# A fused adapter and quantised-MLP kernel: VectorE, ScalarE and GpSimd take their calls in another order, TensorE keeps its own, and two of its waits are narrowed

### What is the reference?

```python
def _fake_quant_lastdim(x):
    s = jnp.maximum(jnp.max(jnp.abs(x), axis=-1, keepdims=True) / 127.0, 1e-08)
    return jnp.clip(jnp.round(x / s), -127.0, 127.0) * s

def _dyn_quant_linear(x, w, b):
    return jnp.einsum('bti,oi->bto', _fake_quant_lastdim(x), _fake_quant_lastdim(w)) + b

def _L0_cond_ref(x, language_ids, W, Wr, A, B):
    base = jnp.einsum('btd,od->bto', x, W)
    logits = jnp.einsum('btd,ed->bte', x, Wr) + one_hot(language_ids) * 5.0
    topw, topi = jax.lax.top_k(logits, 2)
    weights = jax.nn.softmax(topw, axis=-1)
    gates = jnp.sum(jax.nn.one_hot(topi, 8) * weights[..., None], axis=-2)
    h = jnp.einsum('btd,erd->bter', x, A)
    return base + 2.0 * jnp.einsum('bter,bte,eor->bto', h, gates, B)

def _L0_ffn_ref(y, gamma, beta, w1, b1, w3, b3):
    h = _layernorm(y, gamma, beta)
    h = _dyn_quant_linear(h, w1, b1)
    h = jax.nn.gelu(h, approximate=False)
    return _dyn_quant_linear(h, w3, b3)

out = x + _L0_ffn_ref(_L0_cond_ref(x, itok, W, Wr, A, B), gamma, beta, w1, b1, w3, b3)
```

### Which lines change?

Nothing is computed in another way and no instruction is added or dropped. The three lists of VectorE, ScalarE and GpSimd are put into another order; SyncE's and TensorE's lists stay (a loop over `transpose_W` is written out). Two waits of TensorE are narrowed: `base(1)` waits for the two, three or four parts of W that its chunk reads and the bank that it overwrites, where it waited for all four at its start; `product(0,3)` waits for three halves of integer weights and `product(1,3)` for four, where both waited for four. The semaphore of the weights' maxima becomes one for each weight, so that the two may be interleaved.

```diff
@@ -327,44 +328,47 @@
                 nc.gpsimd.tensor_tensor(ln[:, s, :], beta_b[:], ln[:, s, :], ALU.subtract).then_inc(beta_added, 1)
 
 
-            for t in range(0, 4):
-                router_sum(t)
+            router_sum(0)
+            router_sum(1)
+            router_sum(2)
+            router_sum(3)
+            gate_h(0)
             add_b3(0)
-            gate_h(0)
-            for t in range(1, 4):
-                add_b3(t)
+            add_b3(1)
+            rstd_of(0)
+            add_beta(0)
+            rstd_of(1)
             router_sum(4)
-            add_b3(4)
-            rstd_of(0)
             router_sum(5)
-            rstd_of(1)
-            add_beta(0)
             router_sum(6)
+            add_beta(1)
             router_sum(7)
-            add_beta(1)
-            add_b3(5)
-            add_b3(6)
             rstd_of(2)
             gate_h(1)
             add_beta(2)
+            add_b3(2)
             rstd_of(3)
+            add_beta(3)
             add_b1(0)
-            add_beta(3)
-            add_b3(7)
+            add_b3(3)
+            add_b3(4)
             rstd_of(4)
             add_b1(1)
+            add_b3(5)
             add_b1(2)
             rstd_of(5)
             add_b1(3)
+            add_b3(6)
             rstd_of(6)
             times_row(0)
             add_x(0)
+            add_b3(7)
             rstd_of(7)
             times_row(1)
             add_x(1)
             times_row(2)
+            add_x(2)
             times_row(3)
-            add_x(2)
             add_x(3)
 
 
@@ -485,71 +489,74 @@
             high_x(0)
             high_router()
             high_x(1)
+            router_part(0)
             high_x(2)
-            router_part(0)
             high_x(3)
             router_part(1)
-            for c in range(0, 3):
-                high_W(c)
+            high_W(0)
             router_part(2)
+            high_W(1)
+            high_W(2)
             router_part(3)
+            high_x(4)
             high_W(3)
             exponential(0)
-            high_x(4)
+            high_B()
             high_x(5)
-            high_B()
             high_x(6)
             high_h(0)
             round_weight(0, 0)
+            round_weight(0, 1)
+            high_x(7)
+            round_weight(0, 2)
+            round_weight(0, 3)
+            centre(0)
             router_part(4)
-            high_x(7)
-            for c in range(1, 4):
-                round_weight(0, c)
-            centre(0)
             router_part(5)
             centre(1)
+            router_part(6)
             integer_weight(0, 0)
-            router_part(6)
             router_part(7)
-            integer_weight(0, 1)
             copy_row(0)
-            for c in range(0, 3):
-                round_weight(1, c)
             round_q(0, 0)
             exponential(1)
+            round_weight(1, 0)
+            copy_row(1)
+            round_weight(1, 1)
+            round_weight(1, 2)
             round_weight(1, 3)
-            copy_row(1)
-            gelu_table()
             centre(2)
+            integer_weight(0, 1)
             integers(0, 0)
             round_q(0, 1)
+            centre(3)
+            integers(0, 1)
+            high_h(1)
+            round_q(0, 2)
             integer_weight(1, 0)
-            centre(3)
-            integer_weight(1, 1)
-            high_h(1)
-            integers(0, 1)
+            gelu_table()
             gelu(0)
-            round_q(0, 2)
+            round_q(0, 3)
             integers(0, 2)
-            round_q(0, 3)
             gelu(1)
             round_q(1, 0)
             integers(0, 3)
+            gelu(2)
+            integer_weight(1, 1)
+            round_q(0, 4)
             integers(1, 0)
             round_q(1, 1)
-            gelu(2)
-            round_q(0, 4)
             integers(0, 4)
-            gelu(3)
             round_q(1, 2)
             integers(1, 1)
             scale_token(0)
             round_q(0, 5)
+            gelu(3)
+            gelu(4)
+            round_q(1, 3)
             integers(1, 2)
-            gelu(4)
             integers(0, 5)
             round_q(0, 6)
-            round_q(1, 3)
             scale_token(1)
             round_q(1, 4)
             integers(1, 3)
@@ -630,11 +637,11 @@
 
                 dve.wait_ge(wq_in[n][c], 16)
                 nc.vector.tensor_reduce(out=w_amax[n][:, c:c + 1], in_=wq_sb[n][:, c, :], op=ALU.max, axis=AX.X,
-                                        apply_absolute_value=True).then_inc(w_amaxed, 1)
+                                        apply_absolute_value=True).then_inc(w_amaxed[n], 1)
 
             def weight_steps(n):
 
-                dve.wait_ge(w_amaxed, C * (n + 1))
+                dve.wait_ge(w_amaxed[n], C)
                 link(nc.vector.tensor_scalar(w_step[n][:], w_amax[n][:], 1.0 / QMAX, SCALE_MIN, ALU.mult, ALU.max))
                 nc.vector.reciprocal(w_inv[n][:], w_step[n][:]).then_inc(w_stepped, 1)
 
@@ -780,91 +787,93 @@
 
             low_x(0)
             low_router()
-            for t in range(1, 4):
-                low_x(t)
-            for c in range(0, 3):
-                low_W(c)
+            low_x(1)
+            low_x(2)
+            low_x(3)
+            low_W(0)
             weight_amax(0, 0)
             weight_amax(0, 1)
+            low_W(1)
+            low_W(2)
             sort_logits(0)
             choose(0)
+            weight_amax(0, 2)
             low_W(3)
-            weight_amax(0, 2)
             gate(0)
+            weight_amax(0, 3)
+            low_x(4)
             low_B()
-            low_x(4)
-            weight_amax(0, 3)
             low_x(5)
             weight_steps(0)
+            low_x(6)
+            low_h(0)
             weight_amax(1, 0)
-            low_h(0)
-            weight_amax(1, 1)
-            low_x(6)
             low_x(7)
             statistics(0)
+            normalise(0)
             statistics(1)
+            weight_amax(1, 1)
+            largest(0, 0)
+            normalise(1)
+            step_of(0, 0)
             weight_amax(1, 2)
-            normalise(0)
+            inverse_of(0, 0)
             weight_amax(1, 3)
-            normalise(1)
             weight_steps(1)
-            largest(0, 0)
-            step_of(0, 0)
             sort_logits(1)
-            inverse_of(0, 0)
             choose(1)
+            gate(1)
+            statistics(2)
             largest(0, 1)
-            statistics(2)
-            gate(1)
+            normalise(2)
             step_of(0, 1)
             inverse_of(0, 1)
-            normalise(2)
             statistics(3)
+            largest(0, 2)
+            step_of(0, 2)
+            normalise(3)
             rescale(0, 0)
-            largest(0, 2)
-            normalise(3)
-            step_of(0, 2)
+            inverse_of(0, 2)
             low_h(1)
-            inverse_of(0, 2)
-            largest(1, 0)
             largest(0, 3)
             statistics(4)
+            centre(4)
+            rescale(0, 1)
             step_of(0, 3)
-            rescale(0, 1)
-            centre(4)
+            largest(1, 0)
             inverse_of(0, 3)
+            normalise(4)
+            largest(0, 4)
...
@@ -884,19 +893,19 @@
             largest(1, 6)
             rescale(0, 7)
             step_of(1, 6)
-            add_x(4)
             inverse_of(1, 6)
             add_b1(7)
-            rescale(1, 5)
+            add_x(4)
             largest(1, 7)
             step_of(1, 7)
             inverse_of(1, 7)
+            rescale(1, 5)
             add_x(5)
             rescale(1, 6)
             add_x(6)
             rescale_half(0)
+            rescale_half(1)
             add_x_half(0)
-            rescale_half(1)
             add_x_half(1)
 
 
@@ -962,10 +971,7 @@
             def base(t, chunks=range(C)):
 
                 for c in chunks:
-                    if t == 0:
-                        pe.wait_ge(W_lo, c + 1)
-                    if t == 1 and c == 0:
-                        pe.wait_ge(W_lo, C)
+                    pe.wait_ge(W_lo, max(c + 1, 2 if t == 1 else 1))
                     if t >= 2 and c == 0:
                         pe.wait_ge(normed, t - 1)
                     three_passes(bank_y[t % 2][:], (xT_hi[:, t, c, :], xT_lo[:, t, c, :]),
@@ -1038,7 +1044,7 @@
                     pe.wait_ge(r_part, T - 1 + n)
                     pe.wait_ge(w_T, 2 * n + 2)
                 elif t == 3:
-                    pe.wait_ge(w_T, 4)
+                    pe.wait_ge(w_T, 3 + n)
                 else:
                     before = t - (1 if t < 3 else 2)
                     late = before + 1 - (T - (TAIL1, TAIL2)[n])
```

More of the change, by code:

```diff
@@ L175, in program @@
         w_rounded, w_t, w_T = sem("w_rounded"), sem("w_t"), sem("w_T")
-        w_amaxed, w_stepped = sem("w_amaxed"), sem("w_stepped")
+        w_amaxed = [sem("w_amaxed1"), sem("w_amaxed3")]
+        w_stepped = sem("w_stepped")
```

(37 more changed lines are left out.)

### Where does the old version spend its time?

The page is one execution under the profiler, slowest core; times in us unless marked ns, Lnnn a source line. Parts: engine busy times, 40 slices in busy tenths (PEclk is TensorE's granted clock), DMA queues, the critical chain, the costliest instruction groups (busy, mean ns, idle before and its releaser), DMA issues.

```text
span 80.4 us, 1426 instructions
## 1 busy us (share of the span) xinstructions
PE 69.7 (87%) x432; PEld 49.8 (62%) x432; DVE 64.8 (81%) x176; ACT 52.5 (65%) x92; POOL 43.5 (54%) x64
## 2 busy tenths in 40 slices
PE   2998899999569999999999999999999998765510
PEld 1365999898268998887686586686685543221400
DVE  3017649999619999999887899998998999999780
ACT  4208586272239797979998718775947999776300
POOL 4000032200999989990999972672393697960000
PEclk9999999999999999999999999999999999999999
DMA  1599999989995000000000000000001103036343
GB/s 25 152 337 400 402 381 107 238 205 326 225 408 207 0 0 4 8 0 0 0 0 0 4 0 0 0 0 0 0 12 72 58 0 135 0 130 261 130 155 106
DMA packets 9223, 9.02 MB, mean 112 GB/s; under 512 B 4856, under 2 KB 5112, under 8 KB 9216
## 3 DMA queue, kind: packets, MB, share of 16 engines
q1 hardware_dynamic: 9072, 8.93, 35.3%
q10 hardware_dynamic: 144, 0.00, 0.1%
HBM read 6.84 MB, written 2.10 MB: 111 GB/s over the span
## 4 chain that ended last, share of the span: by engine, by line
PE 32%; DVE 21%; SPq 19%; DMA 9%; POOL 7%; issue 5%; ACT 4%; DVEq 0%; ACTq 0%; POOLq 0%
PE bank_y L927 13%; PE bank_z L1050 9%; DMA wq_sb<-in_L_ffn_w 9%; SPq L228 7%; PE bank_t L1050 5%; PE bank_q L1030 4%; SPq L211 4%; DVE w_amax L632 3%; ACT q_mg L452 3%; SPq L215 2%; SPq L223 2%; DVE stats L706 2%; DVE amax L685 2%; DVE ln L732 2%; POOL hg L317 2%
## 5 line engine op out<-in xcount | busy, mean ns | idle before, releaser
L927 PE MATMUL bank_y<-WT_hi,xT_hi 128*128 128x512 f32 x32 | 13.5, 422 | 0.0
L266 POOL TENSOR_TENSOR x_sb<-x_sb,b_b 128x512 f32<-128x512 f32 x8 | 10.2, 1288 | 5.0 <-DMA b_b<-in_L_ffn_b 5.0
L927 PE MATMUL bank_y<-WT_hi,xT_lo 128*128 128x512 f32 x32 | 12.5, 392 | 0.0
L927 PE MATMUL bank_y<-WT_lo,xT_hi 128*128 128x512 f32 x32 | 12.5, 390 | 0.0
L461 ACT ACTIVATE qT<-bank_q 128x512 bf16<-128x512 int16 x16 | 9.5, 598 | 3.9 <-PE bank_q L1030 3.9
L1050 PE MATMUL bank_z<-wqT,qT 128*128 128x512 bf16 x40 | 10.1, 380 | 0.8 <-ACT qT L461 0.7
L310 POOL TENSOR_TENSOR lh<-h_part 128x136 f32<-128x136 f32 x8 | 3.8, 481 | 11.4 <-ACT h_part L393 11.4
L385 ACT CAST xT_hi<-bank_t 128x512 fp32r<-128x512 f32 x8 | 4.6, 589 | 6.8 <-PE bank_t L921 6.7
L939 PE MATMUL bank_z<-RT_w,xT_hi 128*128 128x272 f32 x32 | 8.3, 340 | 0.3 <-DVE RT_w L584 0.3
L1030 PEld LDWEIGHTS bank_q<-ident,q_mg 128*128 128x128 bf16 x64 | 4.0, 98 | 5.4 <-ACT q_mg L452 2.5
L452 ACT ACTIVATE q_mg<-ln,inv 128x512 f32<-128x512 f32 x8 | 5.7, 717 | 2.4 <-DVE inv L700 2.4
(11 more groups left out here) (109 smaller groups left out, 177.7 us busy)
## 6 DMA issues: line engine op xcount, KB each, us to landing
x_sb<-in_x SPq DMA_DIRECT2D x8, 256.0 KB, 5.0
wq_sb<-in_L_ffn_w SPq DMA_DIRECT2D x8, 256.0 KB, 5.9
out<-o_sb SPq DMA_DIRECT2D x7, 256.0 KB, 2.0
W_sb<-in_L_cond_W SPq DMA_DIRECT2D x4, 256.0 KB, 5.0
b_b<-in_L_ffn_b SPq DMA_DIRECT2D x2, 256.0 KB, 5.9
A_sb<-in_L_cond_A SPq DMA_DIRECT2D x1, 256.0 KB, 4.1
B_sb<-in_L_cond_B SPq DMA_DIRECT2D x4, 64.0 KB, 6.1
gamma_b<-in_L_ffn_gamma SPq DMA_DIRECT2D x1, 256.0 KB, 6.6
```

The source lines that it names most:

```text
L266: nc.gpsimd.tensor_tensor(x_sb[:, t, :], x_sb[:, t, :], b3_b[:], ALU.add).then_inc(xb_done, 1)
L927: last = nc.tensor.matmul(dst, lhsT=left[a], rhs=right[b], start=start and k == 0, stop=stop and k == 2)
```

### How fast was the old version?

| what | value |
|---|---|
| time, median of 3 runs (range) | 82.65 us (82.51 to 83.11) |
| the profiled execution's own time | 82.17 us |
| its span in the profile | 80.4 us |
| PE busy | 69.7 us, 87% of the span |
| DVE busy | 64.8 us, 81% |
| ACT busy | 52.5 us, 65% |
| POOL busy | 43.5 us, 54% |
| granted TensorE clock | 1.00 over the whole span |

### Did it help?

The edit cost 2.6% of the run time.

| | before | after |
|---|---|---|
| time, median | 82.84 us | 85.0 us |
| ratio to before, 95% interval | | 1.0258, 1.0207 to 1.0310 |
| span of the profiled execution | 80.4 us | 82.9 us |
| PE / DVE / ACT / POOL busy | 69.7 / 64.8 / 52.5 / 43.5 us | 70.9 / 63.8 / 51.8 / 43.5 us |

What follows compares the result with a forecast made beforehand. TensorE's arrival at its full stretch from 46 to 68 us, and the tail, decide the time. 1.0 to 1.6 us lost, 0.5 won, some loss absorbed: 82.65 + 0.85 = 83.5 us, range 81.9 to 84.9.

Steps and rivals of the forecast that it cites:

- the wait that the forecast rested on: VectorE's largest(1,0) waits for the late gelu(0), with inverse_of(0,3) and normalise(4) behind it; product(0,2) 1 to 1.6 us late.
- TensorE is full from 46 to 68 us: Mid-run TensorE is busy all 22.00 us, so only its arrival there and the tail behind can win or lose time.
- About 1.2 us won by 23 us: Early, gate_h(0) goes first on GpSimd, ending TensorE's 1.59 us wait; later high_W(3) and low_W(3) leave about 1.2 us.
- About 1 us given back: Early on VectorE, normalise(0) right behind statistics(0) waits for the centring and GpSimd's rstd, costing about 1 us.
- product(0,0) near 40.0 us: Around 34 us, some 5.6 us of ScalarE work stands behind exponential(1), so product(0,0) starts near 40.0 instead of 39.60 us.
- The table load makes gelu(0) late: ScalarE's 1.28 us table load moves later, gelu(0) comes near 47.5 us instead of 43.78, and product(0,2) 1 to 1.6 us late.
- The narrower waits of TensorE absorb some of the loss: TensorE's narrowed waits take up some of the 1.0 to 1.6 us lost; no separate size was given.
- 0.5 us won in the tail: At the end, add_x(4), 0.68 us, leaves the way of inverse_of(1,6) and add_b1(7); with both halves' scalings back to back, 0.5 us won.
- a loss of 1.0 to 1.6 us: Loss term of the sum, the same size as the lateness forecast for integers(0,2) and product(0,2).
- the early 1.2 less 1 us: Early stage: about 1.2 us won by 23 us through gate_h(0), about 1 us given back at normalise(0).

### Why the prediction had the direction right and the main cause wrong

The kernel became slower, 85.0 us against 82.84, ratio 1.0258 (1.0207 to 1.0310). The prediction said slower, with 83.5 us and a range up to 84.9; the time lies just above the range, and the loss of about 2.2 us is two and a half times the 0.85 forecast. That the direction came out is in part luck, because the wait that the forecast rested on cost nothing.

**The main cause** is GpSimd's order. It takes its calls strictly one behind the other, and in the new list three calls add_b3 (a bias added to the residual, about 1.28 us each, whose results nothing needs soon) stand between a tile's statistics and the inverse deviation that the tile waits for: add_b3(2) ahead of rstd_of(3), add_b3(3) and add_b3(4) ahead of rstd_of(4). VectorE idled 1.33 us for the first and TensorE 1.06 us behind it at lora(4). With the calls add_b3(2) to add_b3(7) moved so that none stands ahead of rstd_of(3) or rstd_of(4), and nothing else, the kernel took 82.91 us, ratio to before 1.0014 (0.9980 to 1.0048). With add_b3(2) alone moved behind rstd_of(3) it took 83.96 us, and lora(4) started 1.01 us earlier. With GpSimd's new list put alone into the kernel before it took 87.56 us; part of that is other calls of the list and a fall of TensorE's granted clock to 0.50 after a wait. The order of execution can be seen in the timeline: the variance was there at 40.55 us and the first of the two calls for its inverse deviation began at 42.65, with the end of add_beta(2) and then add_b3(2), from 41.28 to 42.57 us, between them. This agrees with the Trainium skill, PSUM — Partial Sum Buffer, section Engine vs sequencer instructions, by which the queues of ScalarE, VectorE and GpSimd are strict first in, first out.

**Step by step.**

- *TensorE is full from 46 to 68 us, so time is decided by when it gets there.* Half right. TensorE was 2.70 us late at product(0,3), at 53.7 us, and 3.01 us late at product(0,7), 18 us later: what was lost ahead was not won back. But 1.05 of the 2.70 us were lost inside that stretch, between lora(4) at 45.7 us and product(0,3), and TensorE was busy for 21.17 of the 22.00 us.
- *About 1.2 us won by 23 us, since gate_h(0) goes first.* Right as to the wait: the 1.59 us wait is gone, and TensorE went from 0.86 us late to 0.47 us early between base(1) and transpose_h(0), 1.33 us. Only 0.47 us were in hand, as it had been 0.86 us behind, 0.56 of them already at router(0), before any call that had changed places.
- *About 1 us given back by normalise(0) standing right behind statistics(0).* The wait is there, 1.06 us of VectorE for rstd. TensorE was 0.24 us less early at transpose_weight(1,0) than at transpose_h(0), so most of it did not reach TensorE.
- *product(0,0) near 40.0 us, because eight calls of ScalarE, 5.6 us of work, stand behind exponential(1), whose input comes near 34.2 us.* The time was close, 40.18 us, by two errors that cancelled: the input came at 34.94 us, and the eight calls took 5.0 us, 35.08 to 40.08. The exponential matters little. With it put back behind three roundings of w3 the kernel took 84.88 us, and integer_weight(0,1), which TensorE waited for, started at 38.72 us instead of 38.58, right behind centre(2), which waited there for VectorE's statistics.
- *The table load makes gelu(0) late, largest(1,0) waits for it, and product(0,2) comes 1 to 1.6 us late.* gelu(0) was late, 48.13 us against 47.5 forecast, but nothing waited for it. With the table load moved into an idle stretch the kernel took 84.59 us, gelu(0) came 1.29 us earlier and product(0,2) 0.08 us earlier. VectorE was busy up to largest(1,0). This is the step that failed: it put the loss on ScalarE's table load, where it was GpSimd's add_b3 calls, which the prediction did not name at all in this stretch. From product(0,0) to product(0,3) TensorE lost 2.12 us. ScalarE's order has a smaller part in it, by another call: integers(0,2) stands behind a round_q that waits 1.12 us for VectorE. With integers(0,2) put ahead of it TensorE took 0.76 us less from lora(4) to product(0,2), but lost it again at the next wait, and the kernel took 84.44 us, within the noise of the kernel after.
- *The narrower waits of TensorE absorb some of the loss.* They won nothing against the kernel before, but the new lists lean on them, as two lines of the timeline after show:

```profile
18.88 0.69 DVE L591 TENSOR_TENSOR WT_lo<-bank_q,WT_hi 128x512 fp32r<-128x512 f32 x1 [0.62 <-ACT WT_hi L415]
...
55.65 1.00 ACT L442 ACTIVATE wqT<-bank_t 128x1024 bf16<-128x1024 int16 x1
```

  The first is low_W(3), which ended at 19.57 us, where base(1) had begun at 18.37; the second is integer_weight(1,1), which ended at 56.65 us, where product(0,3) had begun at 53.72. The old waits would have held both calls. A kernel with the new lists and the old waits was not tried.
- *0.5 us won in the tail.* Right: add_x(4) no longer stands ahead of inverse_of(1,6) and add_b1(7). TensorE's lateness went from 3.01 us at product(0,7) to 2.48 us at the last product, and the wait of the last round_q fell from 0.65 to 0.41 us.

**Where the sum went wrong.** The terms of the sum were a loss of 1.0 to 1.6 us and a gain of 0.5 with something absorbed. Its middle is 0.8 us before anything is absorbed, so the forecast of 0.85 had no room for the absorption that it named, and the early 1.2 less 1 us are not in it. The gain in the tail was 0.53 us. The loss was 2.70 us at product(0,3), and moving six calls of GpSimd took 2.1 us (85.0 to 82.91) away: the term that the sum lacked is the delay of rstd_of(3) and rstd_of(4). The placement of add_b3 was in the diff, and GpSimd's queue could have been added up like ScalarE's: add_beta(2) to 41.3 us, add_b3(2) 1.29, then rstd_of(3).

What stays open: the kernel with the six calls moved has ScalarE's and VectorE's new order and is level with the kernel before. With them TensorE still takes 5.45 us from lora(4) to product(0,2), where it took 4.88 before. It was not tried what those two lists would give with GpSimd's calls in their best places and integers(0,2) ahead of its round_q.

### What carries over to other kernels?

When calls are reordered on in-order engines, look on every engine, the least loaded too, for a long call that is not urgent and now stands ahead of a short one that something waits for; GpSimd was busy half of the time, and a 1.3 us addition ahead of two short calls, 0.8 us together, cost TensorE 1.1 us. Before blaming a late call, look at whether its consumer was idle: a call whose consumer is busy until after it costs nothing, however late it is. And one engine's order is good or bad only beside the others': with the same list of GpSimd the kernel was 2.6% slower than before beside the new lists of the others and 5.9% slower beside the old ones.

### What did the runs show of the hardware?

**Small VectorE calls stretch beside GpSimd.** Some of them took several times as long while GpSimd executed a 128x512 tensor_tensor. In the kernel before, add_beta(1) ran on GpSimd from 32.39 to 33.70 us, and add_b3(5) and add_b3(6) from 33.64 to 36.18 us; here is VectorE's timeline there, then the same calls in the kernel after, with GpSimd idle:

```profile
32.42 0.15 DVE L691 TENSOR_SCALAR step<-amax 128x1 f32<-128x1 f32 x1
32.49 1.27 DVE L645 SCALAR_TENSOR_TENSOR logit<-lang,lh 128x32 f32<-128x32 f32 x1
33.79 0.37 DVE L648 MAX8 top<-logit 128x8 f32<-128x8 f32 x4
34.20 0.77 DVE L584 TENSOR_TENSOR diff<-top 128x4 f32<-128x4 f32 x1
```

```profile
34.13 0.19 DVE L652 SCALAR_TENSOR_TENSOR logit<-lang,lh 128x32 f32<-128x32 f32 x1 [0.21 <-POOL lh L311]
34.35 0.38 DVE L655 MAX8 top<-logit 128x8 f32<-128x8 f32 x4
34.77 0.17 DVE L591 TENSOR_TENSOR diff<-top 128x4 f32<-128x4 f32 x1
```

The logit call took 1.27 us against 0.19 and ended at 33.76 us, just behind GpSimd's call; diff took 0.77 us against 0.17. MAX8, with one input, took about the same, 0.37 and 0.38 us for the four. That fits the Trainium skill, SBUF — State Buffer, section Who interferes with whom: a VectorE call with two inputs in SBUF contends with a GpSimd call that reads SBUF, over a port pair that only one of them holds at a time, while one with at most one SBUF input outside the two-port modes does not contend. The change makes these two calls 1.68 us shorter together, and gains nothing by it here: logit now begins 1.64 us later, behind router_sum(7), and diff ends at 34.94 us, where it ended at 34.97 before.

**TensorE's clock fell after it had waited.** In the kernel before with GpSimd's new list, TensorE was busy 0.97 of the 2 us from 46 to 48 us and 0.52 of the next 2. The granted clock then went from 1.00 to 0.50 (2.4 to 1.2 GHz), where it stayed from 51 to 54 us, and base(5) took 1.61 us longer than in the kernel before. In the profiled executions of the other kernels here it was 1.00 up to TensorE's last matmul.
